# Both FFN products by one level of Strassen's scheme, with streamed weight sums

## The edit

Two blocks (1024 tokens) make a super-block. The FFN products are split in halves of input channels, output channels and tokens, and each 2 x 2 product is made from seven products of sums instead of eight (the Winograd form). A group is one pair of output tiles: seven products of four 128 x 128 x 512 matmuls, on six PSUM banks (`PA`, `PU`, `PF`, two each), with copies between banks by ScalarE (`seed`, `copy_u3`) and VectorE (`copy_u2`). There are 16 groups for the first product and 16 for the second in a super-block, in a mixed order, 128 in all. The weight sums S1 to S4 are made once by VectorE in the first stage from f32 weights cast to bf16, and written to memory beside the plain quarters (7 tiles of 512 columns for each pair); the second stage streams one such piece, 0.92 MB, for each group into a ring of three. The relu tiles' sums T1 and T2 are made by VectorE, T3 and T4 by GpSimd. The residual adds of x1 are made product by product. The host only regroups the weights.

```diff
+NPAIR = WK // 2          # 16
+NSTRIP = 4
+SK = NPAIR // NSTRIP     # 4
+NDP = CK // 2            # 4
+NSB = NBLK // 2          # 4
+GPS = NPAIR + NSTRIP * NDP   # 32
+NGRP = GPS * NSB         # 128
+NPREP = 8
+NRING = 3
+NHB = 5
+S1, S2, A11, A12, S3, A22, S4 = range(7)
+B11, B21, B22, T3, T1, T2, T4 = range(7)
+W_OF = (A11, A12, S4, A22, S1, S2, S3)
+H_OF = (B11, B21, B22, T4, T1, T2, T3)
+ORDER = ([(1, k) for k in range(5)] + [(2, k) for k in range(4)]
+         + [(1, k) for k in range(5, 9)] + [(2, k) for k in range(4, 8)]
+         + [(1, k) for k in range(9, 13)] + [(2, k) for k in range(8, 12)]
+         + [(1, k) for k in range(13, 16)] + [(2, k) for k in range(12, 16)])
+APPLY_AT = ({12: (0, 1), 13: (2, 3), 14: (4, 5), 15: (6, 7)},
+            {27: (0, 1, 2), 28: (3, 4, 5), 29: (6, 7)})
+COMBINE_AT = 30
...
# TensorE
-            def ffn1(b, k, wl):
-            def ffn2(b, k, d):
+            def product(G, i, bank, start):
...
+                if f == 2 and local(G) % NDP == 0:
+                    done = NPAIR * n + SK * (local(G) // NDP) + SK
+                    T.wait_ge((s_ea[1], s_eb[1], s_r22, s_t4, s_t1, s_t2, s_t3)[i], done)
+                for k in range(4):
+                    mm = T.matmul(bank[:, :], ring[G % NRING][:, W_OF[i], k, :], moving(G, i, k),
+                                  start=(start and k == 0), stop=(k == 3), skip_group_check=True)
+                mm.then_inc(s_p[i], 1)
+            def p1(G):
+                if G >= 2:
+                    T.wait_ge(s_ea[kind(G - 2)], count(G - 2))
+                T.wait_ge(s_rgA[G % NRING], 16 * (G // NRING + 1))
+                product(G, 0, PA[G % 2], True)
+            def p2(G): # waits seed(G);             product(G, 1, PA[G % 2], False)
+            def p3(G): # waits ring B, c22(G);      product(G, 2, PF[G % 2], False)
+            def p4(G): # waits ring B, u3(G);       product(G, 3, PU[G % 2], False)
+            def p5(G): # waits ef(G - 2);           product(G, 4, PF[G % 2], True)
+            def p6(G): # waits seed(G);             product(G, 5, PU[G % 2], False)
+            def p7(G): # waits u2(G);               product(G, 6, PU[G % 2], False)
...
-            proj(0)
+            for j in range(CK):
+                proj(0, j)
+                den(1, j)
+            proj(1, 0)
+            proj(1, 1)
+            stats2(0)
+            for j in range(2, CK):
+                proj(1, j)
             for j in range(2, 5):
                 qproj(7, j)
-            stats2(0)
+            stats2(1)
             for j in range(5, CK):
                 qproj(7, j)
+            for G in range(NGRP):
+                n, idx = G // GPS, G % GPS
+                p1(G)
+                if idx == 28:
+                    p4(G - 1)
+                    p3(G - 1)
+                    p2(G)
+                    p5(G)
+                    p6(G)
+                    p7(G)
+                else:
+                    p5(G)
+                    if G >= 1:
+                        p4(G - 1)
...
+                    p6(G)
+                    if G >= 1:
+                        p3(G - 1)
+                    p2(G)
+                    p7(G)
...
# ScalarE: seed(G) copies PA -> PU after p1; copy_u3 copies PU to SBUF after p7;
# evict_21 and evict_11 make relu tiles
# VectorE
+            def combine_weights(q):
+                w = prep[q % NPREP]
+                V.wait_ge(s_pld[q % NPREP], 16 * (q // NPREP + 1))
+                V.tensor_tensor(w[:, S1, :], w[:, S3, :], w[:, A22, :], ALU.add).then_inc(s_pS1, 1)
+                V.wait_ge(s_pS1, q + 1)
+                V.tensor_tensor(w[:, S2, :], w[:, S1, :], w[:, A11, :], ALU.subtract).then_inc(s_pS2, 1)
+                V.tensor_tensor(w[:, S3, :], w[:, A11, :], w[:, S3, :], ALU.subtract)
+                V.wait_ge(s_pS2, q + 1)
+                V.tensor_tensor(w[:, S4, :], w[:, A12, :], w[:, S2, :], ALU.subtract).then_inc(s_prdy, 1)
...
+            def ln_T12(n):
...
+                V.tensor_tensor(lnT[:, 0, :, :], r[:, 1, 0:4, :], r[:, 0, 0:4, :],
+                                ALU.subtract).then_inc(s_lnT, 1)
+                V.wait_ge(s_lnT, 4 * n + 1)
+                V.tensor_tensor(lnT[:, 1, :, :], r[:, 1, 4:8, :], lnT[:, 0, :, :],
+                                ALU.subtract).then_inc(s_lnT, 1)
...
+            def evict_12(G):
...
+                V.scalar_tensor_tensor(h[:, T3, :], PF[G % 2][:, :], b1c[:, j:j + 1], u2[:, c % 2, :],
+                                       ALU.add, ALU.add).then_inc(s_ef[1], 1)
+                V.wait_ge(s_ef[1], c)
+                V.tensor_scalar(h[:, T3, :], h[:, T3, :], 0.0, None, ALU.max).then_inc(s_r12, 1)
+                V.wait_ge(s_r12, c)
+                V.wait_ge(s_ea[1], c)
+                V.tensor_tensor(h[:, T1, :], h[:, T3, :], h[:, B11, :], ALU.subtract).then_inc(s_t1, 1)
+                V.wait_ge(s_t1, c)
+                V.wait_ge(s_r22, c)
+                V.tensor_tensor(h[:, T2, :], h[:, B22, :], h[:, T1, :], ALU.subtract).then_inc(s_t2, 1)
+            # a second-product group is six adds of a bank to x1:
+            # add_22f, add_22u, add_12u, add_12f, add_21, add_11
...
# GpSimd
+            def h_T34(g):
+                c = count(g)
+                h = hB[(c - 1) % NHB]
+                G.wait_ge(s_r22, c)
+                G.wait_ge(s_t1, c)
+                G.tensor_tensor(h[:, T3, :], h[:, B22, :], h[:, T3, :], ALU.subtract).then_inc(s_t3, 1)
+                G.wait_ge(s_t2, c)
+                G.wait_ge(s_eb[1], c)
+                G.tensor_tensor(h[:, T4, :], h[:, B21, :], h[:, T2, :], ALU.subtract).then_inc(s_t4, 1)
...
+            for j in range(1, CK):
+                xsum2(0, j)
+            for j in range(1, 4):
+                xsum2(1, j)
             for c in range(CK):
                 scale2(0, c)
+                if c % 2 == 1:
+                    xsum2(1, 4 + c // 2)
+            for c in range(CK):
+                scale2(1, c)
+            ln_T34(0)
...
# the queue of SyncE: piece of group g into the ring, two groups ahead
+            def load_pieceA(g):
+                if g >= NRING:
+                    Y.wait_ge(s_p[6], g - NRING + 1)
+                Y.dma_start(ring[g % NRING][:, 0:5, :, :].rearrange("p a k c -> p (a k c)"),
+                            wsc_r[PIECE[g % GPS], :, 0:5, :].rearrange("p a c -> p (a c)")
+                            ).then_inc(s_rgA[g % NRING], 16)
...
```

More of the change, by code:

```diff
@@ L22 @@
 NT = N // 128
-NQ = 4
-QW = WK // NQ
 EPS_LN = 1e-5
@@ L106, in build_nc @@
+        O_WP = 80 * KB
+        O_WQ = 96 * KB
+        O_L0 = 112 * KB
+        O_L1 = 120 * KB
+        O_HB = 128 * KB
+        O_RG = 163 * KB
+        O_QO = 184 * KB
+        O_KA = 192 * KB
+        O_KH = 196 * KB
+        O_CB = 200 * KB
+        O_D = 202 * KB
+        O_U3 = 204 * KB
         O_SQ = 206 * KB
         O_C = 207 * KB
-        w1_sb = AT("w1_sb", [128, CK, W], BF16, O_W1)
+        xa = AT("xa", [128, 2, CK, NB], BF16, O_X1)
+        xsq = AT("xsq", [128, 2, NB], BF16, O_LT)
@@ L134, in build_nc @@
[L134 to L138, removed]
-        zt = AT("zt", [128, 2, NB], F32, O_KA)
[L140 to L143, removed]
+        raw = [AT(f"raw{k}", [128, 2, CK, NB], BF16, O_WP + 16 * KB * k) for k in range(2)]
@@ new lines, in build_nc @@
+        lnT = AT("lnT", [128, 3, 4, NB], BF16, O_L0)
+        u2 = AT("u2", [128, 2, NB], F32, O_L0 + 12 * KB)
+        hB = [AT(f"hB{k}", [128, 7, NB], BF16, O_HB + 7 * KB * k) for k in range(NHB)]
+        ring = [AT(f"ring{k}", [128, 7, 4, 128], BF16, O_RG + 7 * KB * k) for k in range(NRING)]
+        qz01 = [AT("qz0", [128, CK, NB], BF16, O_HB), AT("qz1", [128, CK, NB], BF16, O_HB + 8 * KB)]
+        qzn = AT("qzn", [128, CK, NB], BF16, O_QO)
+        zt = AT("zt", [128, 2, NB], F32, O_KA)
@@ L189, in build_nc @@
         s_mevV = S("s_mevV")
-        s_q = S("s_q")
-        s_xb = [S("s_xb0"), S("s_xb1")]
+        s_q = [S("s_q0"), S("s_q1")]
+        s_xb = [S(f"s_xb{k}") for k in range(4)]
         s_mmden = S("s_mmden")
@@ L209, in build_nc @@
         s_lnx2 = S("s_lnx2")
[L210 to L214, removed]
+        s_ost = [S(f"s_ost{k}") for k in range(4)]
         s_dve = S("s_dve")
         s_act = S("s_act")
+        s_pld = [S(f"s_pld{k}") for k in range(NPREP)]
+        s_pS1 = S("s_pS1")
+        s_pS2 = S("s_pS2")
+        s_prdy = S("s_prdy")
+        s_pst = [S(f"s_pst{k}") for k in range(NPREP)]
+        s_rgA = [S(f"s_rgA{k}") for k in range(NRING)]
+        s_rgB = [S(f"s_rgB{k}") for k in range(NRING)]
+        s_lnT = S("s_lnT")
+        s_p = [S(f"s_p{k}") for k in range(7)]
+        s_seed = S("s_seed")
+        s_ea = [None, S("s_ea1"), S("s_ea2")]
+        s_eb = [None, S("s_eb1"), S("s_eb2")]
+        s_ef = [None, S("s_ef1"), S("s_ef2")]
+        s_u2 = [None, S("s_u2_1"), S("s_u2_2")]
+        s_u3 = [None, S("s_u3_1"), S("s_u3_2")]
+        s_c22 = [None, S("s_c22_1"), S("s_c22_2")]
+        s_r22 = S("s_r22")
```

(184 more changed lines are left out.)

597 lines of the change are left out of this document (376 added, 221 removed).

## The program it belongs to

```python
def attn(x, w_qkv, w_proj, b_proj):          # 16 heads of 64, relu features
    q, k, v = split(x @ w_qkv.T)
    q, k = relu(q), relu(k)
    z = 1 / (einsum('bhd,bhdn->bhn', k.sum(-1), q) + eps)
    context = einsum('bhdn,bhen->bhde', v, k)
    out = einsum('bhde,bhen->bhdn', context, q) * z
    return out @ w_proj.T + b_proj
def ffn(x, w1, b1, w2, b2):                  # 1024 -> 4096 -> 1024
    return relu(x @ w1 + b1) @ w2 + b2
x = x + attn(layernorm(x), ...)              # x: (8, 4096, 1024) f32
x = x + ffn(layernorm(x), ...)
```

## Where the time went without the edit

| | |
|---|---|
| time, median of 3 runs | 1457.34 us |
| span of the profiled execution, slowest core | 1457.5 us |
| the other cores' spans | 1449.8 to 1454.9 us |
| busy: TensorE, VectorE, ScalarE, GpSimd | 1389.6, 593.9, 476.9, 262.6 us |
| matmuls | 6560 |
| granted TensorE clock over the span | 0.990 |
| DMA | 85.12 MB, mean 58 GB/s |

### Its profile

The page is one execution under the profiler, slowest core; times in us unless marked ns, Lnnn a source line. Parts: engine busy times, 40 slices in busy tenths (PEclk is TensorE's granted clock), DMA queues, the critical chain, the costliest instruction groups (busy, mean ns, idle before and its releaser), DMA issues.

```text
span 1457.5 us, 18930 instructions; the slowest of 8 cores (1449.8 to 1457.5 us)
## 1 busy us (share of the span) xinstructions
PE 1389.6 (95%) x6560; PEld 630.3 (43%) x6560; DVE 593.9 (41%) x881; ACT 476.9 (33%) x757; POOL 262.6 (18%) x189
## 2 busy tenths in 40 slices
PE   2699999999987999999999999999999999999998
PEld 0244444444432444444444444444444444444444
DVE  5465565674352343224334322433432243343122
ACT  2344444443441422422142242214224221422211
POOL 3123322222132022002202200220220022022000
PEclk9899999999999999999999999999999999999999
DMA  9985577203577001200400120040012004001001
GB/s 131 165 115 75 93 116 116 44 16 87 85 132 159 1 1 58 87 1 1 145 1 1 58 87 1 1 145 1 1 58 87 1 0 145 1 1 58 0 1 58
DMA packets 65563, 85.12 MB, mean 58 GB/s; under 512 B 1984, under 2 KB 44992, under 8 KB 65472
## 3 DMA queue, kind: packets, MB, share of 16 engines
q0 software_dynamic: 31248, 33.56, 16.9%
q1 hardware_dynamic: 34224, 50.36, 10.6%
HBM read 92.30 MB, written 25.17 MB: 81 GB/s over the span
## 4 chain that ended last, share of the span: by engine, by line
PE 88%; DMA 5%; DVE 2%; POOL 2%; issue 1%; ACT 1%; another core or an unknown queue 0%; DVEq 0%; POOLq 0%; ACTq 0%; SPq 0%
PE PB L383 29%; PE PB L396 28%; PE PB L279 14%; PE PB L348 7%; PE PB L265 6%; DMA xa<-xT 3%; DMA qz<-qsc 2%; POOL sumx L903 1%; PE PB L288 1%; PE PB L333 1%; POOL tmp L913 1%; DVE tmp L700 1%; DVE lnx L703 0%; POOL wq_sb L920 0%; DVE x1b L757 0%
## 5 line engine op out<-in xcount | busy, mean ns | idle before, releaser
L396 PE MATMUL PB<-h,w 128*128 128x512 bf16 x2048 | 455.3, 380 | 3.1 <-DVE x1a L803 1.8
L383 PE MATMUL PB<-ln,w_sb 128*128 128x512 bf16 x2016 | 443.8, 379 | 0.3 <-ACT h L576 0.3
L576 ACT ACTIVATE h<-PB,b1c_sb 128x512 bf16<-128x512 f32 x256 | 175.6, 687 | 491.2 <-PE PB L383 482.6
L396 PEld LDWEIGHTS PB<-h,w 128*128 128x128 bf16 x2048 | 199.7, 98 | 248.7 <-issue 11.6
L383 PEld LDWEIGHTS PB<-ln,w_sb 128*128 128x128 bf16 x2016 | 197.2, 98 | 238.4 <-issue 0.7
L265 PE MATMUL PB<-lnx,wq_sb 128*128 128x512 bf16 x480 | 110.1, 387 | 10.4 <-ACT qout L518 10.4
L279 PE MATMUL PB<-wk_sb,lnx 128*128 128x512 bf16 x512 | 117.4, 383 | 2.4 <-DVE lnx L703 2.4
L279 PE MATMUL PB<-wv_sb,lnx 128*128 128x512 bf16 x512 | 115.9, 379 | 1.7 <-DMA wv_sb<-wqkvT 1.7
L348 PE MATMUL PB<-qz,m_sb 128*128 128x512 bf16 x512 | 113.5, 383 | 1.1 <-DVE qz L739 1.1
L891 POOL TENSOR_TENSOR kacc<-kacc,kt 128x1024 f32<-128x1024 f32 x31 | 69.7, 2250 | 230.6 <-ACT kt L528 225.9
L803 DVE TENSOR_TENSOR x1b<-x1b,PB 128x512 f32<-128x512 f32 x96 | 65.8, 686 | 109.2 <-PE PB L396 109.1
(11 more groups left out here) (99 smaller groups left out, 889.0 us busy)
## 6 DMA issues: line engine op xcount, KB each, us to landing
w_sb<-w POOLq DMA_DIRECT2D x8, 1024.0 KB, 28.2
qsc<-qout SPq DMA_DIRECT2D x16, 512.0 KB, 11.8
qz<-qsc SPq DMA_DIRECT2D x8, 1024.0 KB, 11.5
x1a<-xT SPq DMA_DIRECT2D x4, 2048.0 KB, 9.4
w<-w POOLq DMA_DIRECT2D x4, 2048.0 KB, 22.9
x1b<-xT SPq DMA_DIRECT2D x4, 2048.0 KB, 9.4
outT<-x1a SPq DMA_DIRECT2D x16, 512.0 KB, 3.1
outT<-x1b SPq DMA_DIRECT2D x16, 512.0 KB, 2.9
```

The lines of the kernel that those rows point to most:

```text
L383: mm = T.matmul(PB[n % 2][:, :], w1_sb[:, c, w * 128:(w + 1) * 128], ln2[:, c, :], start=(c == 0), stop=(c == CK - 1))
L396: mm = T.matmul(PB[2 + m % 2][:, :], w2_sb[k][:, wl, d * 128:(d + 1) * 128], h[:, wl, :], start=(wl == 0), stop=(wl == QW - 1))
L576: A.activation(h[:, wl, :], PB[bank][:, :], AF.Relu, bias=b1c[:, QW * k + wl:QW * k + wl + 1]).then_inc(s_hev, 1)
```

## On the chip

New time over old: 1.066, so slower.

The changed kernel takes 1560.79 us (median of 5 runs) against 1457.34: ratio 1.066, 95% interval 1.059 to 1.074. It is 7% slower, where 4% faster was forecast.

A forecast was written before the change was run, and what follows sets the result against it. The prediction took TensorE to bound the FFN and summed 1457 - 111 + 10 + 18 + 21 + 4 = 1399 us, stated as 1397 us, with a range of 1366 to 1432 us.

The forecast's parts named there:

- 53 us of new waits: Across the kernel: 10 us small group waits, 18 us where order has no slack, 21 us before the first group, 4 us weights.
- The matmul term: FFN on TensorE: seven products instead of eight make 4096 matmuls 3584, 512 x 216 ns = 111 us less.
- the relu groups need less: FFN relu groups: VectorE needs less than in second-product groups (5.5 us or more); eviction order leaves one to two products' slack.
- Waits in the groups: FFN: 10 us of small waits over 128 groups, plus 18 us over four super-blocks where the order has no slack.
- The transition: Before the first FFN group: two blocks to normalise, TensorE waits 25 us where it waited about 4, so 21 us.
- The weight sums: First stage: preparing the weights fits in VectorE's idle half; 4 us allowed.
- The clock: Whole kernel: the clock stays as it is, with no time added.
- The stream: FFN weight pieces, 0.92 MB per group: 4.1 us each, requested two groups ahead, so it should not bind.
- The strongest way to the other side: FFN: crossed chains between banks, copies and VectorE leave TensorE 1 us per group, not 0.08; 118 us more, near 1515 us.
- slower by over 2%: Whole kernel: outcome given chance 0.06, against 0.84 for faster by over 2% and 0.10 for within 2%.

## Review

### Why the prediction was wrong

The forecast was 1397 us: 1457 less 111 us for 512 matmuls, plus 53 us of new waits. The matmul term was right, since 512 fewer ran, at the same 216 ns. What failed is the other side of the sum. On core 7, whose clock had no long lowered stretch, the kernel took 1526 us, so about 180 us were lost where 53 were allowed. The failed step is the one that costed each VectorE operation at the length it has alone and took the work as hidden where the sum fitted: "the relu groups need less" and the weight sums "in VectorE's idle half".

**The main cause: VectorE, slowed and delayed by work that it shares with GpSimd.** With three pieces of that work (24 of the 32 weight sums, GpSimd's T3 and T4, GpSimd's layernorm work) all cut to 8 of 512 columns and the order kept, the kernel took 1418 us on an undisturbed core, 108 us less than 1526, and 1426 us as the median of its runs, 2% below the kernel before. The largest of the three is T3 and T4: cut alone they took 50 us off the FFN. And what costs most is their collision with VectorE, not the work: with T3 and T4 moved to VectorE, which then has 61 us more of sums to do, the FFN was 33 us shorter, 963.8 us instead of 996.9 (23 to 33 us on six cores). T2 took 1.33 us beside GpSimd's T3 and 0.50 us without it. Of the 180 us, 142 are added waits of TensorE, nearly all for VectorE. The rest fits the lower clock behind those waits: granted clocks of 0.95, 0.86 and 0.98 in the three stretches where they were 0.98, 0.93 and 1.00 give about 40 us by estimate. Not explained by the three cuts are 72 us, from 1418 down to 1346; in that run TensorE still waited 40 us in the FFN, mostly for VectorE.

**Waits in the groups, 28 us forecast, 104 us lost.** The step said that VectorE has 4.1 us of additions in a group of 6.05 us, 5.5 us or more with side work, and that the relu groups need less. The additions were right (0.685 us each, and they read a PSUM bank). The relu groups were not. Beside T3 and T4 a bf16 subtraction went from 0.43 to 1.41 us and a scaling of q from 0.69 to 1.04 on average, and evictions for which TensorE waits come later in VectorE's fixed order. It waited 34 us for the 22 tile and 30 us for additions to x1, the longest (3.4 to 4.0 us) where the shifts (additions of the layernorm's shift row) stand beside relu or last groups. The new waits make 80 us of the 104. Most of the rest is a granted clock of 0.98 instead of 1.00 in this stretch, with the falls behind such waits: after one of 3.6 us, 28 matmuls took 8.8 us and not 6.2. With the three pieces of work cut, the clock there was back at 1.00.

The Trainium skill (SBUF — State Buffer, the section SBUF: two separate sides) says that VectorE and GpSimd share a pair of ports, that an operation of VectorE with two SBUF inputs takes it against a GpSimd operation that reads SBUF, and that the one that comes second "fully blocks". The traces agree: T2 starts 0.03 us after T3 (1.15 us) and ends 0.29 us after it; a weight sum met by a 2.4 us GpSimd addition takes 2.16 us instead of 0.42; additions with one input in PSUM keep 0.685 us.

**The transition, 21 us forecast, 33 us measured.** The forecast named the chain of two blocks' layernorm sums between GpSimd and VectorE, and 25 us of waiting. TensorE waits 35 us there. With GpSimd's part cut to 8 of 512 columns 10 us went, all behind the first block's statistics. The 53.3 us before them, 43.6 in the kernel before, did not move; there VectorE and ScalarE take turns, 3.4 us for each tile of `proj`, which the forecast did not name. Putting the shift row back in PSUM for these two blocks, which ends the collision of scalings and additions there, gave 1 to 2 us. How the larger part divides between those turns and VectorE's order behind them was not taken apart.

**The weight sums, 4 us forecast, 42 us measured.** The step said that they fit in VectorE's idle half of the first stage. The share of idle time was the wrong measure: they stand in VectorE's order between the statistics and the scalings of each block, and TensorE waits at the end of that chain, 5 us for a block. Its waits in this stage grew by 33 us; the clock went from 0.98 to 0.95. With 24 of the 32 pieces cut and the DMA traffic unchanged, 25 us came back. The other 17 us are the eight full pieces and what no run took apart.

**The clock, 0 us forecast, 33 us measured on the slowest core.** "The clock stays as it is" had no row behind it. Between 600 and 700 us the granted clock was 0.80 on core 4, between the two levels of 1.2 and 2.4 GHz, and 0.97 on core 7 of the same die. The cores go in pairs: 0, 1, 4 and 5 had this stretch, 2, 3, 6 and 7 did not. With the kernel run again, core 0 (clock 0.928) took 1569 us and core 2 (0.964) 1526 us with the same 94 us of waits in the FFN. The Trainium skill (TensorE: Matmul & The Clock Gate, the section Seeing it yourself) describes a peak-current limit that takes a whole die to 13/16. The level agrees: nineteen of the twenty 5 us pieces of that stretch have 0.81. That it takes a whole die at a time does not hold in this execution, and the measurement decides. What sets it off in this kernel more than in the one before is open.

**The stream, right.** With the weight stream cut to a seventh, the FFN kept its 996.9 us and its waits to 0.1 us. On other cores of the full kernel TensorE waited up to 8.4 us for pieces.

**The strongest way to the other side** was seen: chains between banks, copies and VectorE, 1 us a group, about 1515 us. The loss in the FFN was 0.8 us a group, and 1526 us is close, though it got there in part by the first stage and the transition. All of "slower by over 2%" had a chance of 0.06, which rested on the operations' lengths alone.

### What to carry to other kernels

Before giving a second engine some elementwise work to relieve VectorE, count what it takes back: here a GpSimd subtraction of 1.15 to 1.26 us cost VectorE up to 1 us when both read two tiles from SBUF, and doing these subtractions on VectorE itself, at 0.44 to 0.52 us, made the FFN shorter by 23 to 33 us. An engine's idle share says nothing about work put into a chain at whose end TensorE waits; place it by that chain. And when a change nearly doubles the load of the engine that frees the banks, the forecast of a matmul saving must be made from that engine's order and not from its sum.

### What was not expected of the hardware

- A bf16 operation of 128 x 512 with both inputs in SBUF took 0.42 to 0.43 us on VectorE alone and mostly 1.4 to 2.2 us when GpSimd was at work on SBUF; an f32 addition with a PSUM input took 0.69 us either way. Two inputs are not needed for it: a relu of one bf16 tile, 0.29 us alone, took 1.36 us when it started 0.05 us after a GpSimd scaling.

```profile
760.63 2.54 POOL L1243 TENSOR_TENSOR tmp<-x,rstd 128x512 f32<-128x512 f32 x2
760.68 1.36 DVE L1012 TENSOR_SCALAR hB<-hB 128x512 bf16<-128x512 bf16 x1
```

- A row kept in PSUM instead of SBUF let VectorE's additions (0.69 us) run inside GpSimd's scalings (1.23 us each): eight of each in 10 us instead of about 14.
- Stretches of a granted clock of 0.81 came on pairs of cores and at different times on the two pairs of a die, not on the die as a whole, in the profiled execution: between 600 and 650 us 0.81 on cores 4 and 5 and 1.00 on cores 6 and 7.
